# Second group's row scatters in bursts of four with a wait for their landing, and four block outputs put ahead of them

## What was changed

GpSimd first issues the puts of blocks 0 to 3, then the 16 scatters of the second group, with a wait after every four until all that went out have landed, and one such wait at the end; then the puts of blocks 4 to 15, with a wait ahead of block 8 and of block 12 until the put of the block before has landed. The puts from block 16 on are as they were. The targets of the first group's puts, which put 0 waits for, are computed by VectorE in block 1 and no longer in block 5.

```diff
+        PUT_FIRST = 4
+        BURST = 4
@@
-        in_moe = {0: [("h2norm",), ("h2turn", 0)], 1: [("h2turn", 1), ("carry",)], 2: [("route",), ("top",)],
-                  3: [("rank",), ("slots",)], 5: [("targets", 0), ("shift",)], 7: [("exps",)], 9: [("weights",)],
+        in_moe = {0: [("h2norm",), ("h2turn", 0)], 1: [("h2turn", 1), ("carry",), ("targets", 0)], 2: [("route",), ("top",)],
+                  3: [("rank",), ("slots",)], 5: [("shift",)], 7: [("exps",)], 9: [("weights",)],
@@
             pool.wait_ge(s_h2, NB)
+            for i in range(PUT_FIRST):
+                put_block(i)
             for t in range(TH):
                 for k in range(2):
+                    n = 2 * t + k
+                    if n and n % BURST == 0:
+                        pool.wait_ge(s_sc[1], 16 * n)
                     scatter(1, t, k)
-            for i in range(FIRST):
+            pool.wait_ge(s_sc[1], 16 * 2 * TH)
+            for i in range(PUT_FIRST, FIRST):
+                if i > PUT_FIRST and i % YR == 0:
+                    pool.wait_ge(s_yst[(i - 1) % YR], 16 * (i // YR))
                 put_block(i)
```

## The program it belongs to

```python
def moe_block(x, router_w, Wg, Wu, Wd):          # after the Mamba block, on the normalised rows
    hs = x.reshape(-1, D)                         # 2048 tokens of 128
    rw = softmax(hs @ router_w)
    top_w, sel = top_k(rw, 2)
    out = zeros_like(hs)
    for e in range(8):
        w_e = where(sel == e, top_w, 0.0).sum(-1)
        ye = silu(hs @ Wg[e]) * (hs @ Wu[e]) @ Wd[e]     # FFN = 512
        out = out + w_e[:, None] * ye
    return out
```

## Where the time went without the edit

| | |
|---|---|
| median of 3 runs | 671.36 us (668.58 to 671.72) |
| the profiled execution | 670.45 us, span 668.7 us |
| TensorE busy | 555.8 us (83%) |
| VectorE busy | 473.5 us (71%) |
| ScalarE busy | 389.8 us (58%) |
| GpSimd busy | 320.1 us (48%) |
| GpSimd, puts (L964) | 41 of 989 ns |
| GpSimd, scatters (L956) | 32 of 994 ns |

### Profiler output for the unedited kernel

How to read it: one execution, slowest core, us unless ns; L and a number is a source line. 1 busy time by engine, 2 the same in 40 slices (tenths; PEclk the granted TensorE clock), 3 DMA queues, 4 the chain that set the end, 5 groups by cost and what they waited for, 6 DMA issues and landing times. The chain is left out here.

```text
span 668.7 us, 11038 instructions
## 1 busy us (share of the span) xinstructions
PE 555.8 (83%) x3546; PEld 362.9 (54%) x3546; DVE 473.5 (71%) x1282; ACT 389.8 (58%) x648; POOL 320.1 (48%) x278
## 2 busy tenths in 40 slices
PE   2967899678786788799999998558799999898887
PEld 1423344224354555699999897225454545445465
DVE  4859998898989998564435753687776878875063
ACT  1677757666765687368667555033475565665731
POOL 5259998887896996217785324221020131102010
PEclk9969999798898999899999999659999999999999
DMA  5844454445545753101512003421022012000001
GB/s 144 295 162 160 156 178 150 143 135 160 170 158 177 198 155 117 33 9 58 149 47 87 23 17 95 110 68 48 9 68 55 3 52 62 4 2 3 1 17 48
DMA packets 48251, 62.29 MB, mean 93 GB/s; under 512 B 7459, under 2 KB 28339, under 8 KB 47939
## 3 DMA queue, kind: packets, MB, share of 16 engines
q1 hardware_dynamic: 43010, 55.98, 27.8%
q0 software_dynamic: 2336, 4.82, 2.1%
q10 hardware_dynamic: 2848, 0.78, 0.6%
HBM read 44.50 MB, written 8.86 MB: 80 GB/s over the span
## 5 line engine op out<-in xcount | busy, mean ns | idle before, releaser
L1919 PE MATMUL ps<-arena 128*128 128x128 f32 (+11 forms) x2046 | 318.4, 332 | 39.1 <-DVE arena L1837 16.6
L1919 PEld LDWEIGHTS ps<-arena 128*128 128x128 f32 (+3 forms) x2046 | 194.7, 155 | 128.4 <-issue 56.1
L1688 DVE TENSOR_TENSOR_SCAN arena<-ps,arena 128x512 f32<-128x512 f32 x128 | 149.6, 1207 | 16.9 <-ACT ps L1285 12.2
L983 POOL TENSOR_TENSOR arena<-arena 128x1024 f32<-128x1024 f32 x64 | 127.8, 2017 | 19.6 <-DVE arena L1675 19.1
L1919 PE MATMUL ps<-arena,ident 128*128 128x512 f32 x216 | 108.4, 637 | 32.3 <-DVE arena L1700 32.2
L1837 DVE CUSTOM_DVE_ANT_0 arena<-ps,cmask 128x128 f32<-128x128 f32 (+3 forms) x256 | 111.5, 487 | 29.8 <-PE ps L1919 29.4
L1285 ACT ACTIVATE ps<-arena 128x512 f32<-128x512 f32 x128 | 87.4, 689 | 45.4 <-DVE arena L1688 43.5
L1919 PEld LDWEIGHTS ps<-arena,ident 128*128 128x128 f32 x216 | 41.9, 204 | 86.7 <-DVE arena L1700 43.9
L1356 ACT ACTIVATE arena<-ps 128x1024 f32<-128x1024 f32 (+3 forms) x86 | 57.1, 708 | 36.2 <-PE ps L1919 35.6
L1893 DVE TENSOR_TENSOR arena<-arena,ps 128x512 f32<-128x512 f32 x41 | 28.2, 687 | 54.5 <-PE ps L1919 35.0
L964 POOL DMA_INDIRECT moe_out<-arena,xT x41 | 40.5, 989 | 38.3 <-DVE arena L1863 32.8
(11 more groups left out here) (255 smaller groups left out, 694.5 us busy)
## 6 DMA issues: line engine op xcount, KB each, us to landing
arena<-bc_rows SPq DMA_DIRECT2D x118, 256.0 KB, 3.6
arena<-arena SPq DMA_DIRECT2D x64, 64.0 KB
arena<-arena SPq DMA_DIRECT2D x28, 128.0 KB, 2.4
arena<-in_L_attn_a_Wg SPq DMA_DIRECT2D x8, 256.0 KB, 4.2
arena<-in_L_attn_a_Wu SPq DMA_DIRECT2D x8, 256.0 KB, 4.7
arena<-moe_out SPq DMA_DIRECT2D x4, 512.0 KB, 4.5
moe_rows<-arena SPq DMA_DIRECT2D x1, 1365.0 KB, 12.3
moe_rows<-arena SPq DMA_DIRECT2D x1, 1300.0 KB, 10.2
```

Of the source, the lines that this page charges most:

```text
L983: G.tensor_tensor(dBx[:, g % RING, :, :], dx[:, :, cs], bs[:, g % BS, :].unsqueeze(1).to_broadcast([P, CT, L]), ALU.mult).then_inc(s_dbx, 1)
L1688: V.tensor_tensor_scan(hst[:, g % STATES, e, :], bank(6 + e), dBx[:, g % RING, e, :], 0.0, ALU.mult, ALU.add).then_inc(s_scan, 1)
L1919: return T.matmul(o, l, rr, start=start, stop=stop)
```

## Measured

Change in run time: +1.1%.

| | before | changed |
|---|---|---|
| median | 670.36 us (668.54 to 673.94, 10 runs) | 677.97 us (675.46 to 679.94, 10 runs) |
| ratio | | 1.0112, 95% interval 1.0085 to 1.0138 |
| the profiled execution | 670.45 us, span 668.7 us | 678.99 us, span 677.2 us |
| GpSimd, puts | 41 of 989 ns | 41 of 972 ns |

The changed kernel is 1.1% slower, some 7.5 us. In the two profiled executions the output of block 0 is ready at 283.89 us before and at 284.63 us after: 0.74 us that lie ahead of everything the change touches.

The account below looks back on a forecast made before the run. GpSimd's put queue, feeding combine(0) without slack, was the bound: 3.8 us saved by early puts, scatters 1.3 us later, waits adding 9 to 12 us; put 23 5 to 8 us later, perhaps 1 us hidden: 677 us, range 671.5 to 682.

Parts of the forecast that it names:

- The direction: Whole kernel: slower by over 0.5%, chance 0.75; within 0.5% 0.16, faster by over 0.5% 0.09.
- the source: GpSimd's queue: waiting for scatters and puts to land makes it stand longer, 9 to 12 us in all.
- the late rows: Second group's rows: last scatter about 5 us later, a stall of 2 to 3 us, not added to the later one.
- the queue of puts: GpSimd's puts into combine(0): a path without slack; late outputs stop VectorE and the blocks behind, perhaps 1 us hidden.
- Put 23: Last put before the load of the outputs for combine(0): goes out 5 to 8 us later, at about 362.5.
- The six waits: GpSimd's queue: 1.0 to 1.5 us longer four times, 2.5 to 2.9 us twice, 9 to 12 us in all.
- The rows' delay: Second group's last scatter, issued at 315.92 before, would go out about 5 us later.
- The slack of 3 us: Second group's rows: needed some 3 us after they come in the kernel before the change.
- the 336.92 us given for put 16: GpSimd's timeline before the change: the prediction's time for put 16 going out.

## Afterwards

### Why the prediction was right in the time and wrong in the path

**The time.** 677 us was predicted and 677.97 measured (ratio to before 1.0112, interval 1.0085 to 1.0138). The direction and the source (waits for landings in GpSimd's queue) were right; the path by which they reach the end was not. That the size came out is in part luck: the waits delay two paths, and the one that set the time was late by nearly as much (6.8 us) as the one that was forecast to (7.0 us).

**The main cause.** All shifts here are counted from the output of block 0. The waits between the scatters send the last scatter of the second group out 6.8 us later, the load of these rows begins 7.1 us later, and that load had only about 3 us of slack against block 16, the first that needs them. TensorE stands 3.9 us until the rows come, its granted clock falls to half meanwhile, and the next block of 24 matmuls takes 5.44 us instead of 2.84. Together that is 6.5 us; the next outputs are 6.8 us later and the last block's 7.0 us. That the slow block is the clock's and not the load's beside it shows in the kernel before, where the same load runs beside blocks of 2.84 us at granted clock 1.00. Holding back the load alone by 7 us, in the kernel before and with GpSimd's order untouched, gave 678.77 us (4 runs) against 671.08 us, ratio 1.0102 (1.0042 to 1.0162), with the same 3.88 us wait and a block of 5.36 us. Holding it back by 3.9 us gave a wait of 1.0 us, no drop of the clock, and no measurable loss (669.73 us, ratio 0.9984).

**The step that failed.** The prediction saw both paths: the late rows as a stall of 2 to 3 us that "lies inside the later one", and the queue of puts (the scatters of block outputs to `moe_out`), which delays the outputs that VectorE adds in `combine(0)`, as the one that sets the time. It is the other way round. Put 23, the last one that the load of these outputs waits for, did go out 7.0 us later (5 to 8 were forecast), but VectorE's own work ahead of `combine(0)` was by then 6.4 us later, so it waited only 1.1 us for the outputs, against 0.3 before. Taking out the waits between the puts left the time where it was: 678.39 us, ratio 1.0105, with VectorE's wait back at 0.3 us.

**The terms that were mis-sized.** The six waits were forecast at 9 to 12 us in all and took 10.5: 1.9, 1.3 and 1.5 us between the scatters, 1.3 behind the last, 3.3 and 1.2 between the puts. The rows' delay was taken as 5 us and was 7: the three waits between the scatters cost 4.7 us, the put of block 3 ahead of the scatters 1.5 us, longer issues 0.6 us. The slack of 3 us was right, so the wait was 3.9 us and not 2 to 3. And the prediction had no term for the clock, 2.6 us. A misreading changes nothing in the sum: the 336.92 us given for put 16 is block 15's put, and block 16's went out at 338.18. In the traces the granted clock was 1.00 before the wait, 0.50 behind the 3.9 us one and still 1.00 behind the 1.0 us one. The Trainium skill's page "TensorE: Matmul & The Clock Gate" (section "What's actually happening") says that a clock gate slows the array according to how busy it has been; the traces agree.

**What was right and lay hidden.** The put queue is a loss of its own underneath. With the waits between the scatters taken out and all else of the change kept, the rows were in time, but VectorE waited 3.1 us in `combine(0)`, TensorE stood 3.7 us, and the kernel still took 676.59 us, ratio 1.0060 (1.0023 to 1.0098), not clearly less than the changed kernel. So either path alone is enough for a loss. In the changed kernel the stall for the rows comes first and covers most of the second: VectorE's wait for the outputs adds 0.8 us, not another 4.

**What the change could bring.** Little. The puts landed in 2.2 us (median) instead of 3.8, but the one whose landing the outputs' load waits for, put 23, gained nothing: the load began 2.3 us after put 23 went out, before the change and after. The four early puts without any waits took 671.48 us, ratio 1.0008: GpSimd's idle time was used, at no gain.

**What stays open.** With the waits between the puts taken out, the profiled execution shows a shift of 4.3 us at the last block, while the median of the timed runs is some 7 us above before. In that execution the load of the rows began 5.6 us later than before the change and not 7.1, and TensorE stood 2.7 us, which fits the same slack of some 3 us; whether other executions of it stand longer, a single profile does not show.

### What to carry to other kernels

When a change delays two things that meet the same engines, do not ask only which delay is longer: ask which consumer comes first, since the first stall moves the second consumer as well and hides its wait. Price a stall of TensorE as the wait plus the stretch at half clock behind it; here a wait of 1.0 us moved the blocks behind it by 1.4 to 1.6 us, one of 3.9 us by 6.8. A wait for landing in an issuing queue costs the landing less what the next issue would have taken anyway (here 1.2 to 1.9 us more where the landing took 2.2 to 2.4 us in the median, 3.3 us where a put ran beside the load of the rows), and it is the last item of the queue that gets the sum, so compare that sum with the slack of whoever needs the last item.

### What the runs showed of the hardware

A scatter of 128 rows lands 2.4 us (median) after its issue with the bursts and 2.3 us without them, so the back-to-back queue was not slowing the scatters. The Trainium skill's page "DMA: Bandwidth & Descriptors" (section "Anatomy of one DMA — SWDGE (gpsimd) path") gives a fixed cost of about 2.0 us for a DMA issued by GpSimd, most of it completion; the 2.3 to 2.4 us here agree. The puts did land sooner, 2.2 us (median) against 3.8, but not clearly because of the bursts: with the early puts and no waits the median was 2.2 us as well, and with GpSimd's order of before and only the load of the rows held back it was 2.5 us. Why it was 3.8 us in the kernel before stays open. Beside the load of the second group's 1.6 MB the puts landed late in the changed kernel too: the three that went out from 324 to 330 us took 4.9 us (median), the six from 330 to 342 us 2.2 us.

The stall of 1.0 us left the granted clock at 1.00; those of 2.7 and 3.9 us were followed by a stretch at 0.50, with blocks of 4.31 and 5.36 to 5.44 us instead of 2.84. In the kernel without the waits between the scatters a stall of 3.7 us was followed by a stretch at 0.50 as well.
